# Reordering head pairs, early outputs and the first local block of a transformer layer on eight cores

## The chip, the cores and the metric

The kernel runs on one Trainium2 chip, the same program on its 8 cores, one batch element of 2048 tokens on each; the cores exchange nothing. A core has TensorE (PE, matmuls, with its weight loads PEld), VectorE (DVE), ScalarE (ACT), GpSimd (POOL) and SyncE (SP), which issues most DMAs. Each engine works through its own list of instructions in order and waits on semaphores. The time is that of the slowest core, in microseconds of device time. The kernel before took 2106.87 us (median of 3 runs, 2105.96 to 2112.31).

## What is computed

The reference has two stages, for each batch element:

```
def _L0_attn_ref(x, ...):                    # 16 heads of 64, 2048 tokens, 1024 wide
    scores = einsum(q, k) * rel_emb[clip(abs(i - j), 0, 16)]
    scores = where(causal, -inf, scores); attn = softmax(scores / 8)
    return (attn @ v) @ Wo + bo
def _layer(x, ...):                          # twice
    q, k, v = split(shift_token(x) @ wqkv)   # 8 heads of 64
    q, k = rotary_xpos(l2norm(q) * qs, l2norm(k) * ks)
    x = x + local_attention(q, k, v) @ wo    # windows of 512: own and previous
    a, g = split(layernorm(shift_token(x)) @ w1 + b1)
    x = x + (a * gelu(g)) @ w2 + b2
x = layernorm(x + attn(x)); x = layernorm(x + two layers)
```

The first stage is called dense here. Its output, normed, is x1; the two layers work on blocks of 512 tokens.

## The kernel before

**Dense stage.** The 16 heads are worked as 8 pairs p. A pair has four rows of queries, qt = 0 to 3, of 512 tokens each. A row is a sum over keys, cut into units: 3, 7, 11 and 15 of them for qt 0 to 3, so 36 a pair and 288 in all, numbered n. A unit is U (scores on PE, L629), an exponential on ACT (L1190, into one of seven buffers), for units near the diagonal a table on DVE (L952) and a mask on POOL, and X (context on PE, L648). At the end of a row comes CD: two Ln and an Exp on ACT (L1199, L1201) and two products on DVE (L963), before the next row may use the context bank. Between the units PE gets other work: the projections DQ, DK, DV of the next pair (L583, L587), and near the end of the stage what follows.

**Outputs of the dense stage.** OP (L715) multiplies 128 tokens (a chunk, 16 of them) of the context by half of Wo, 8 matmuls; two OPs a chunk, 32 in all. It needs the row of its chunk done in all 8 pairs. DVE adds the result to x (L1039; the first 12 OPs at L1037), takes statistics (L1047, L1050, L1055: L1S and L1N), ACT norms the chunk (L1257: L1A), SP stores it (L1594: L1O). What DVE adds to must have been loaded (LDA and LDS, SP, L1541, L1543, L1586) and the bias bo added by a DMA that accumulates, issued by POOL (AB, L1425). Chunks 0 to 11 lie in three buffers X; chunks 12 to 15 in four staging buffers S3, which are free only when the first block's rotation is over (`u` of step 7) and the last exponential is done. DVE waits once for AB of chunks 6 to 11 together:

```
e.wait_ge(*(k.s.ld_bo0.at(5) if t.i < 6 else k.s.ld_bo1.at(11)))
```

OPs from number 12 on use four PSUM banks (the two of the scores) in turn, so the fifth waits for DVE on the first. The weights of the feed-forward part overlie Wo and are loaded after the last OP.

**A local block n** (8: four blocks in two layers): TH transposes 512 tokens (L738), V (L752) and QK (L764, 8 of them) project, NR (two matmuls, L772 and L776, POOL L1483 and L1488, DVE L1073 and L1078, ACT L1283 and L1285) rotates and norms, QN (L1087) scales; then for each of 4 head pairs S (scores, L792), an exponential (L1305), a mask on POOL (L1499), AV (L810), CN on DVE (L1096 to L1107); then WO (L825, 8 of them, DVE L1115), XS (SP copies, L1639 to L1648), ST (L1121 to L1124), RS (ACT), AP (L1131, L1133), TN (transposes, L738). Then the feed-forward slots F of the block run (L854, L875), and beside them the next local block. From the first F on, PE has 8 times 65 slots of such work.

**The order** is one list for all engines: `timeline()` gives each step a position in slots, and each engine takes the steps that concern it, sorted by position. One dense unit is one slot. `FIRST_LOCAL` is where block 0 begins. AB, OP, LDS, LDA have positions of their own. Nothing else decides the order; a step that comes too soon waits and holds up what stands behind it on its engine.

Of the kernel before, what the change touches and what calls it, by code (L numbers as in the profile page):

```python
# [254 lines left out]
NU = len(UNITS)  # L255
NG = 8 * NU
D0 = -400
ROW_GAP = 3.0
FIRST_LOCAL = D0 + 7 * NU + 21.3
# [17 lines left out]
def timeline():  # L277
# [23 lines left out]
    for n in range(NG):  # L301
        u = UNITS[n % NU]
# [12 lines left out]
    for p in range(1, 8):  # L315
# [25 lines left out]
    for ch in range(12):  # L341
        put(D0 + 4 * NU + 30 + 8 * ch if ch < 6 else start + 28.3 + 0.6 * (ch - 6), "AB", 0, ch)
    for j in range(4):
        put(start + 25, "LDS", 0, 12 + j)
        put(start + 34.3 + 0.6 * j, "AB", 0, 12 + j)
    for ch in range(16):
        for dh in range(2):
            g = 2 * ch + dh
            if ch < 4:
                at = D0 + 7 * NU + 9.5 + 1.0 * g  # L350
            elif ch < 6:
                at = D0 + 7 * NU + 22 + 2 * (g - 8)
# [9 lines left out]
    put(start + 57.2, "LDB", 0)  # L362
    put(3 * PHASE + 2, "LDB", 4)
    for n in range(8):
        base = PHASE * (n - 1) if n else FIRST_LOCAL
        early = base - PHASE if n else D0 + 7 * NU + 4
# [70 lines left out]
EARLY_OUT = 12  # L437

# [395 lines left out]
def tensor_ffn_in(k, e, v, n, s, u, part):  # L834
    if part == 0:
# [108 lines left out]
def vector_near(k, e, v, n):  # L944
    u = UNITS[n % NU]
# [805 lines left out]
```

## Time and profile before

| what | value |
|---|---|
| median of 3 runs | 2106.87 us |
| profiled execution | 2115.3 us |
| its span (slowest core, 7) | 2113.7 us |
| spans of the 8 cores | 2081.8 to 2113.7 us |
| PE busy | 1898.5 us, 90% |
| dense units on PE | 68.4 to 565.1 us |
| block 0 after that, to the first F | 565.1 to 690.25 us |
| feed-forward slots | 690.25 us to the end |

The profiled execution took 1.6 us more than its span. Times in the rows are from the start of the span of core 7. A row of a timeline merges neighbouring instructions of one line; in brackets stands how long the engine had nothing to do before it and whose end it waited for.

### The profile page before, as it was taken

How to read it: one execution, taken by the hardware profiler on the slowest of the kernel's cores; microseconds unless marked ns; L12 is line 12 of the kernel's file. 1: busy time of each engine (PE TensorE's matmuls, PEld its weight loads, DVE VectorE, ACT ScalarE, POOL GpSimd, SP SyncE). 2: the span in 40 equal slices, each digit the busy share in tenths (PEclk: the TensorE clock that was granted, in tenths of full speed). 3: DMA queues.
4: the chain of work that ended last, by engine and by line, in shares of the span. 5: the costliest groups of instructions: out<-in, count | busy, mean ns of one | idle time of the engine just before them, and what ended most of it. 6: DMA issues, size and time to landing. Idle time of an engine off the chain costs nothing.

```text
span 2113.7 us, 30518 instructions; the slowest of 8 cores (2081.8 to 2113.7 us)
## 1 busy us (share of the span) xinstructions
PE 1898.5 (90%) x9336; PEld 810.8 (38%) x9336; DVE 897.9 (42%) x1488; ACT 1009.7 (48%) x1233; POOL 577.8 (27%) x615
## 2 busy tenths in 40 slices
PE   6899898888867999999989999999998999999996
PEld 2333332223323434443443444444344344434442
DVE  2444444344457053425415343542544534354422
ACT  0477777787533355237235614713733471473310
POOL 3333333432340243223124312221312332131200
PEclk9999999998977789999999999999999999999998
DMA  9233636633474656976885755457447445634752
GB/s 130 51 61 60 99 75 117 109 72 95 130 159 152 172 135 139 203 200 170 205 197 165 190 189 179 150 179 206 129 139 224 135 140 168 200 96 119 206 151 99
DMA packets 118382, 306.14 MB, mean 145 GB/s; under 512 B 15698, under 2 KB 20562, under 8 KB 115508
## 3 DMA queue, kind: packets, MB, share of 16 engines
q1 hardware_dynamic: 105156, 232.22, 34.6%
q0 software_dynamic: 13072, 71.97, 21.5%
q8 instruction: 84, 1.38, 0.3%
q14 instruction: 70, 0.57, 0.1%
HBM read 325.75 MB, written 67.63 MB: 186 GB/s over the span
## 4 chain that ended last, share of the span: by engine, by line
PE 70%; ACT 9%; DVE 7%; issue 6%; DMA 5%; SPq 1%; POOL 1%; ACTq 0%; DVEq 0%; POOLq 0%
PE PS L854 23%; PE PS L875 10%; PE PS L648 6%; PE PS L764 6%; PE PS L629 4%; PE PS L587 4%; PE PS L810 3%; PE PS L752 3%; PE PS L825 3%; DMA M<-wfB 2%; ACT M L1190 2%; PE PS L738 2%; PE PS L583 2%; PE PS L715 2%; PE PS L792 2%
## 5 line engine op out<-in xcount | busy, mean ns | idle before, releaser
L854 PE MATMUL PS<-M 128*128 128x512 bf16 (+1 forms) x2752 | 666.6, 386 | 15.0 <-DMA M<-wfB 9.6
L854 PEld LDWEIGHTS PS<-M 128*128 128x128 bf16 (+1 forms) x2752 | 261.0, 100 | 327.4 <-issue 77.8
L1190 ACT ACTIVATE M<-PS,DS 128x1024 bf16<-128x1024 f32 (+1 forms) x288 | 296.7, 1063 | 102.5 <-DVE PS L952 74.8
L875 PE MATMUL PS<-M 128*128 128x512 bf16 (+1 forms) x1408 | 341.8, 382 | 0.0
L1142 DVE SCALAR_TENSOR_TENSOR M<-PS,COL,M 128x512 bf16<-128x512 f32 (+1 forms) x176 | 131.1, 748 | 375.0 <-PE PS L854 280.5
L1499 POOL TENSOR_TENSOR M<-M,MSK 128x256 bf16<-128x256 bf16 (+1 forms) x152 | 140.3, 923 | 321.9 <-ACT M L1305 321.5
L1305 ACT ACTIVATE M<-PS,LMX 128x1024 bf16<-128x1024 f32 (+3 forms) x152 | 158.7, 1044 | 120.7 <-PE PS L792 120.2
L875 PEld LDWEIGHTS PS<-M 128*128 128x128 bf16 (+1 forms) x1408 | 136.6, 98 | 168.3 <-issue 32.9
L1483 POOL TENSOR_TENSOR M<-M 128x512 bf16<-128x512 bf16 x64 | 66.5, 1038 | 382.2 <-DVE M L1062 315.9
L648 PE MATMUL PS<-M 128*128 128x512 bf16 (+3 forms) x640 | 166.6, 364 | 3.8 <-POOL M L1408 2.2
L587 PE MATMUL PS<-M 128*128 128x512 bf16 x512 | 143.7, 390 | 25.6 <-DMA M<-xB 20.0
L1510 POOL TENSOR_TENSOR M<-M 128x1024 f32<-128x1024 f32 x32 | 74.2, 2347 | 306.5 <-DVE M L1133 258.3
L629 PE MATMUL PS<-M 64*128 64x512 bf16 (+7 forms) x880 | 113.4, 310 | 45.4 <-ACT M L1190 44.4
L1337 ACT ACTIVATE M<-PS,COL 128x512 f32<-128x512 f32 (+1 forms) x176 | 114.1, 685 | 70.8 <-PE PS L854 69.7
L764 PE MATMUL PS<-M 128*128 128x512 bf16 x512 | 126.7, 391 | 5.6 <-DVE M L1073 4.6
L738 PE MATMUL PS<-EYE,M 128*128 128x128 f32 x512 | 83.6, 291 | 41.8 <-DVE M L1133 30.6
L1311 ACT ACTIVATE RSL<-MVL,DS 128x4 f32<-128x4 f32 x8 | 2.4, 297 | 241.7 <-DVE MVL L1124 241.7
L1158 DVE TENSOR_TENSOR M<-M,PS 128x512 f32<-128x512 f32 x64 | 42.1, 688 | 135.0 <-PE PS L875 135.0
L629 PEld LDWEIGHTS PS<-M 64*128 64x128 bf16 x880 | 34.0, 94 | 162.6 <-issue 162.4
L1062 DVE CAST M<-PS 128x512 bf16<-128x512 f32 x64 | 44.3, 692 | 119.6 <-PE PS L764 119.6
L792 PE MATMUL PS<-M 64*128 64x512 bf16 (+1 forms) x448 | 58.1, 307 | 40.4 <-ACT M L1305 40.1
L738 PEld LDWEIGHTS PS<-EYE,M 128*128 128x128 f32 x512 | 66.3, 150 | 72.8 <-issue 55.3
(109 smaller groups left out, 2190.6 us busy)
## 6 DMA issues: line engine op xcount, KB each, us to landing
M<-wfB SPq DMA_DIRECT2D x520, 256.0 KB, 3.3
wfB<-wfH POOLq DMA_DIRECT2D x64, 512.0 KB, 7.7
M<-wlB SPq DMA_DIRECT2D x64, 512.0 KB, 4.4
wlB<-wlH POOLq DMA_DIRECT2D x16, 512.0 KB, 6.0
M<-boH POOLq DMA_DIRECT2D x16, 512.0 KB, 10.9
M<-TrigH SPq DMA_DIRECT2D x8, 1024.0 KB, 7.2
x1spill<-M SPq DMA_DIRECT2D x16, 512.0 KB, 2.7
xmid<-M SPq DMA_DIRECT2D x16, 512.0 KB, 5.5
```

The source lines that it names most:

```text
L587: mm = e.matmul(k.gbank(g), w, v.XB[:, c, 512 * t.i:512 * t.i + 512], start=c == 0, stop=c == 7)
L629: mm = e.matmul(s[:, 512 * h + lo:512 * h + hi], v.K[p % 2][rows, 128 * piece.c:128 * piece.c + 128], q[rows, at:at + hi - lo], start=True ...
L648: mm = e.matmul(k.bank(2, h)[:, piece.q:piece.q + piece.hi - piece.lo], v.V[p // 4][:, piece.c, p % 4, 64 * h:64 * h + 128], v.A[:, n % 7, ...
L738: mm = e.transpose(k.gbank(g)[:, 128 * i:128 * i + 128], src, k.EYE[:, :])
L764: mm = e.matmul(k.gbank(g), w[:, c, side, :], v.HT[:, c, tok:tok + 512], start=c == 0, stop=c == 7)
L854: mm = e.matmul(out, w[:, c, 0:rows], v.HN[n % 2][:, c, :], start=c == 0, stop=c == 7)
L875: mm = e.matmul(k.bank(i // 2, i % 2), v.MC[0:rows, kk, 128 * i:128 * i + 128], w[0:rows, kk % 2, :], start=kk == 0, stop=kk == 21)
L1142: e.scalar_tensor_tensor(v.MC[0:rows, kk, :], k.bank(in_bank(u) // 2, in_bank(u) % 2)[0:rows, :], k.COL[0:rows, n // 4, kk:kk + 1], v.G[kk ...
L1190: e.activation(v.A[:, n % 7, :, lo:512], s[:, :, lo:512], AF.Exp, bias=v.bias[p % 2][:, u.qt:u.qt + 1]).then_inc(*k.s.prob.tick(n))
L1305: e.activation(a[:, :, lo:hi], k.ps[2][:, :].rearrange("p (h t) -> p h t", h=2)[:, :, lo:hi], AF.Exp, bias=k.LMX[:, 4 + l:5 + l], scale=8. ...
L1337: e.activation(v.G[kk % 2][lo:hi, :], k.bank(in_bank(u) // 2, in_bank(u) % 2)[lo:hi, :], AF.Gelu, bias=k.COL[lo:hi, n // 4, 22 + kk:23 + k ...
L1499: e.tensor_tensor(a, a, mask, op=ALU.mult).then_inc(*k.s.smask.tick(q))
```

## The change

Four edits, all to positions and to the numbers that follow from them. (1) Pair 6 and pair 7 are no longer worked one after the other. Their rows come as (6, 3), (6, 0), (6, 2), (7, 0), (6, 1), (7, 1), (7, 2), (7, 3), first the pair and then qt. Row (7, 0), the last that chunks 0 to 3 need, ends with unit 247 instead of 254. (2) The projections of pair 7 are spread over 28 slots instead of 33. (3) Block 0 begins at slot 261.2 of the dense stage instead of 273.3; its TH steps stand 0.6 slots apart instead of 1, its QK steps 2 apart instead of 1, and its scores keep their place (290.9 against 292.0). (4) Chunks 12 to 14 are loaded and put out first, then 6 to 10, then 11 and 15, which come after WO; SP loads three of the staged chunks ahead of the last rows of X.

```
+def dense_order():
+    out = [(p, u) for p in range(6) for u in UNITS]
+    for p, qt in ((6, 3), (6, 0), (6, 2), (7, 0), (6, 1), (7, 1), (7, 2), (7, 3)):
+        out += [(p, u) for u in UNITS if u.qt == qt]
+    return out
-FIRST_LOCAL = D0 + 7 * NU + 21.3
+FIRST_LOCAL = D0 + 6 * NU + 45.2
...
-        span = weight[NU * (p - 1):NU * (p - 1) + 33]
+        slots = 28 if p == 7 else 33
+        span = weight[NU * (p - 1):NU * (p - 1) + slots]
...
-        put(D0 + 4 * NU + 30 + 8 * ch if ch < 6 else start + 28.3 + 0.6 * (ch - 6), "AB", 0, ch)
-    for j in range(4):
-        put(start + 25, "LDS", 0, 12 + j)
-        put(start + 34.3 + 0.6 * j, "AB", 0, 12 + j)
+        put(D0 + 4 * NU + 26 + 7 * ch if ch < 6 else start + 41 + 0.6 * (ch - 6), "AB", 0, ch)
+    for j in range(3):
+        put(start + 28.6, "LDS", 0, 12 + j)
+        put(start + 30.6 + 0.6 * j, "AB", 0, 12 + j)
+    put(ended + 0.3, "LDS", 0, 15)
+    put(start + 45, "AB", 0, 15)
...
             if ch < 4:
-                at = D0 + 7 * NU + 9.5 + 1.0 * g
+                at = D0 + 6 * NU + 36.3 + 0.8 * g
...
-                at = start + 33 + g - 12
+                at = start + (62.6 + 0.9 * (g - 22) if ch == 11 else 64.4 + 0.9 * (g - 30))
...
+LATE_OUT = [2 * t.i + t.j for t in TIMELINE if t.kind == "OP" and 2 * t.i + t.j >= EARLY_OUT]
+OUT_NO = {i: q for q, i in enumerate(LATE_OUT)}
...
-        e.wait_ge(*k.s.opr.at(i - 4))
+        e.wait_ge(*k.s.opr.at(LATE_OUT[OUT_NO[i] - 4]))
...
-        e.wait_ge(*k.s.op.at(31))
+        e.wait_ge(*k.s.op.at(LATE_OUT[-1]))
```

The other lines make each wait follow the new order (`ORDER`, `FIRST_OF`, `LAST_OF`). No instruction's shape changes. The line numbers of the new kernel are 24 higher from OP on: OP is L739, QK L788, NR L796 and L800, S L816, AV L834, WO L849, U L653, X L672, AB L1449, the mask of the scores L1523.

**PE at the end of the dense stage.** Before, from the third QK step on (L764 QK, L772 and L776 NR, L648 the last units' context, L792 S):

```order
L764 MATMUL PS<-M 128x512 x8
L772 MATMUL PS<-M,PRM 128x512
L776 MATMUL PS<-M,PRM 128x512
L648 MATMUL PS<-M 128x512 x2
L764 MATMUL PS<-M 128x512 x8
L648 MATMUL PS<-M 128x512 x2
L764 MATMUL PS<-M 128x512 x8
L764 MATMUL PS<-M 128x512 x8
L772 MATMUL PS<-M,PRM 128x512
L776 MATMUL PS<-M,PRM 128x512
L764 MATMUL PS<-M 128x512 x8
L792 MATMUL PS<-M 128x512 x2
```

In the new kernel, from the NR of the third step to the last context:

```order
L788 MATMUL PS<-M 128x512 x8
L653 MATMUL PS<-M 128x512 x2
L796 MATMUL PS<-M,PRM 128x512
L800 MATMUL PS<-M,PRM 128x512
L672 MATMUL PS<-M 128x512 x2
L653 MATMUL PS<-M 128x512 x2
L672 MATMUL PS<-M 128x256 x2
L788 MATMUL PS<-M 128x512 x8
L653 MATMUL PS<-M 128x512 x2
L796 MATMUL PS<-M,PRM 128x512
L800 MATMUL PS<-M,PRM 128x512
L672 MATMUL PS<-M 128x512 x2
```

Before, four of the eight QK steps and six of the eight NR steps stood behind the last context product; now QK and NR steps are spaced out between units, and all of them stand ahead of it.

**PE behind the dense stage.** Before, S of the first pair end and the first OPs follow after AV of the second pair (L715 OP):

```order
L792 MATMUL PS<-M 128x384 x2
L792 MATMUL PS<-M 128x256 x2
L792 MATMUL PS<-M 128x128 x2
L792 MATMUL PS<-M 128x512 x2
L715 MATMUL PS<-M 128x512 x8
L792 MATMUL PS<-M 128x384 x2
L715 MATMUL PS<-M 128x512 x8
L792 MATMUL PS<-M 128x256 x2
L715 MATMUL PS<-M 128x512 x16
L792 MATMUL PS<-M 128x128 x2
L715 MATMUL PS<-M 128x512 x16
```

Now, from the first S on (L739 OP; the first two OPs are those of chunk 12):

```order
L816 MATMUL PS<-M 128x512 x2
L816 MATMUL PS<-M 128x384 x2
L816 MATMUL PS<-M 128x256 x2
L816 MATMUL PS<-M 128x128 x2
L739 MATMUL PS<-M 128x512 x16
L816 MATMUL PS<-M 128x512 x2
L739 MATMUL PS<-M 128x512 x8
L816 MATMUL PS<-M 128x384 x2
L739 MATMUL PS<-M 128x512 x8
L816 MATMUL PS<-M 128x256 x2
```

Left out in both are the eight rows of AV of one pair. The first OP behind the dense stage stood behind AV of the second pair, and stands ahead of AV of the first now.

**POOL, where it issues AB** (L1425 before, L1449 now; L1499 before, L1523 now, the masks of the scores):

```order
L1499 TENSOR_TENSOR M<-M,MSK 128x2x128 x5
L1425 DMA M<-boH 128x1024
L1499 TENSOR_TENSOR M<-M,MSK 128x2x128
L1425 DMA M<-boH 128x1024 x2
L1499 TENSOR_TENSOR M<-M,MSK 128x2x128
L1425 DMA M<-boH 128x1024 x3
L1499 TENSOR_TENSOR M<-M,MSK 128x2x128 x2
L1425 DMA M<-boH 128x1024 x2
L1499 TENSOR_TENSOR M<-M,MSK 128x2x128
L1425 DMA M<-boH 128x1024 x2
```

```order
L1523 TENSOR_TENSOR M<-M,MSK 128x2x128
L1449 DMA M<-boH 128x1024 x2
L1523 TENSOR_TENSOR M<-M,MSK 128x2x128
L1449 DMA M<-boH 128x1024
L1523 TENSOR_TENSOR M<-M,MSK 128x2x128 x5
L1449 DMA M<-boH 128x1024
L1523 TENSOR_TENSOR M<-M,MSK 128x2x128
L1449 DMA M<-boH 128x1024 x2
L1523 TENSOR_TENSOR M<-M,MSK 128x2x128
L1449 DMA M<-boH 128x1024 x3
L1523 TENSOR_TENSOR M<-M,MSK 128x2x128
L1449 DMA M<-boH 128x1024
```

Before, the first AB stood behind six masks and was chunk 6's. Now AB of chunks 12 and 13 stands behind the first mask, that of chunk 14 behind the second, and the first AB of chunks 6 to 11 behind seven.

## Rows read from the trace of the kernel before

**Rows 1.** the page: busy time, share of the span, instructions

```profile
PE 1898.5 (90%) x9336; PEld 810.8 (38%) x9336; DVE 897.9 (42%) x1488; ACT 1009.7 (48%) x1233; POOL 577.8 (27%) x615
```

**Rows 2.** busy time by stretch (start:end, length, PE, PEld, DVE, ACT, POOL, PEclk, DMA share, GB/s)

```profile
476.00:565.00 89.00, 75.48 (x378) 30.18 (x378) 35.46 (x66) 60.51 (x81) 19.86 (x24) 0.88 0.30 88
565.00:589.00 24.00, 13.55 (x51) 4.53 (x49) 17.11 (x23) 11.55 (x17) 12.37 (x12) 0.92 0.56 169
589.00:603.00 14.00, 5.40 (x22) 1.98 (x23) 7.21 (x12) 6.65 (x9) 7.72 (x12) 0.50 0.65 171
603.00:619.00 16.00, 10.06 (x46) 4.16 (x44) 3.97 (x8) 1.59 (x2) 7.50 (x10) 0.82 1.06 205
619.00:667.00 48.00, 46.60 (x184) 18.86 (x184) 39.42 (x76) 16.77 (x31) 3.33 (x5) 0.81 0.43 130
667.00:681.00 14.00, 0.00 (x0) 0.00 (x0) 12.04 (x26) 3.37 (x6) 0.00 (x0) 0.58 0.86 264
```

**Rows 3.** PE timeline (start, us, line, tiles, count, idle before it and releaser)

```profile
560.67 0.38 PE L776 MATMUL PS<-M,PRM 128*128 128x512 bf16 x1 [0.83 <-DVE M L1062]
...
564.49 0.59 PE L648 MATMUL PS<-M 128*128 128x512 bf16 x2
564.92 1.91 PE L764 MATMUL PS<-M 128*128 128x512 bf16 x8
...
575.31 3.37 PE L764 MATMUL PS<-M 128*128 128x512 bf16 x8 [2.73 <-DVE M L1073]
...
597.73 0.40 PE L792 MATMUL PS<-M 64*128 64x256 bf16 x2 [1.15 <-ACT M L1305]
...
609.27 3.63 PE L715 MATMUL PS<-M 128*128 128x512 bf16 x16
...
662.60 2.28 PE L825 MATMUL PS<-M 128*128 128x512 bf16 x8
...
681.12 1.94 PE L738 MATMUL PS<-EYE,M 128*128 128x128 f32 x8 [14.14 <-DVE M L1133]
...
699.78 0.72 PE L738 MATMUL PS<-EYE,M 128*128 128x128 f32 x4 [3.07 <-ACT M L1266]
```

**Rows 4.** waits, 565 to 700 us: who for whom, us in total, times, longest

```profile
DVE M L1039 <- DMA M<-boH: 10.4, 1, 10.4
...
ACT M L1283 <- PE PS L776: 5.1, 2, 2.9
```

**Rows 5.** POOL timeline, the first AB; then landing of all AB (L1425)

```profile
598.35 0.90 POOL L1425 DMA_DIRECT2D M<-boH  x1
...
DMA to landing us min/median/max: 6.5/13.3/17.4
```

**Rows 6.** ACT timeline (one row), then DVE's

```profile
567.66 0.63 ACT L1201 ACTIVATE M<-M 128x512 f32<-128x512 f32 x1
...
571.98 1.41 DVE L963 TENSOR_TENSOR M<-PS,M 64x512 bf16<-64x512 f32 x2
...
633.24 0.69 DVE L1039 TENSOR_TENSOR M<-M,PS 128x512 f32<-128x512 f32 x1
...
635.54 0.14 DVE L1055 SCALAR_TENSOR_TENSOR NM<-MV,RS 128x1 f32<-128x1 f32 x1
...
669.54 0.69 DVE L1121 BATCH_NORM_STATS2 STL<-M 128x6 f32<-128x512 f32 x1
...
677.13 0.55 DVE L1131 TENSOR_SCALAR M<-M,MVL,RSL 128x512 f32<-128x512 f32 x1 [0.80 <-ACT RSL L1314]
```

**Rows 7.** landing of the staged chunks' loads (L1586)

```profile
DMA to landing us min/median/max: 5.2/7.2/8.5
```

**Rows 8.** DMA queues: 598 to 603 us (packets, MB, share), then 603 to 619

```profile
q0 software_dynamic: 71, 0.29, 55.2%
q1 hardware_dynamic: 253, 0.89, 46.3%
...
q0 software_dynamic: 894, 3.27, 106.0%
```

More of the change, by code:

```diff
@@ L256 @@
 NG = 8 * NU
+def dense_order():
[3 more added lines that the diff above has]
+    return out
+ORDER = dense_order()
+FIRST_OF = [min(n for n in range(NG) if ORDER[n][0] == p) for p in range(8)]
+LAST_OF = [max(n for n in range(NG) if ORDER[n][0] == p) for p in range(8)]
 D0 = -400
 ROW_GAP = 3.0
-FIRST_LOCAL = D0 + 7 * NU + 21.3
+FIRST_LOCAL = D0 + 6 * NU + 45.2
 def woven(p):
@@ L301, in timeline @@
     for n in range(NG):
-        u = UNITS[n % NU]
+        u = ORDER[n][1]
         put(D0 + n, "U", n)
@@ L322, in timeline @@
                 items += [(item, part) for part in range(4 if item[0] in ("DQ", "DK", "DV") else 1)]
-        span = weight[NU * (p - 1):NU * (p - 1) + 33]
-        filled = [sum(span[0:j]) / sum(span) for j in range(34)]
+        slots = 28 if p == 7 else 33
+        span = weight[NU * (p - 1):NU * (p - 1) + slots]
+        filled = [sum(span[0:j]) / sum(span) for j in range(slots + 1)]
         for i, entry in enumerate(items):
@@ L328, in timeline @@
                 share = i / len(items)
-                j = max(j for j in range(33) if filled[j] <= share)
+                j = max(j for j in range(slots) if filled[j] <= share)
                 at = base + 0.55 + j + (share - filled[j]) / (filled[j + 1] - filled[j])
@@ L369, in timeline @@
         put(early + (52.6 if n else 0), "LDW", n, 2)
-        for j, at in ((3, 11.5), (4, 11.6), (5, 13.5), (6, 15.5), (7, 17.5)):
+        for j, at in ((3, 11.5), (4, 11.6), (5, 13.5), (6, 15.5), (7, 17.5)) if n else ((3, 9.6), (4, 9.7), (5, 12.5), (6, 16.5), (7, 20.5)):
             put(base + at, "LDW", n, j)
-        put(base - 8 if n else D0 + 7 * NU + 1, "TRIG", n)
+        put(base - 8 if n else D0 + 6 * NU + 30, "TRIG", n)
         put(base, "COL", n)
         for d in range(8):
-            put(base + 0.3 + d, "TH", n, d)
+            put(base + 0.3 + (d if n else 0.6 * d), "TH", n, d)
         for i in range(4):
-            put(base + 8.3 + i, "V", n, i)
+            put(base + (8.3 if n else 5.5) + i, "V", n, i)
         for j in range(8):
-            put(base + 12.3 + j, "QK", n, j)
-            put(base + 14.8 + j, "NR", n, j)
-            put(base + 16.6 + j, "QN", n, j)
+            at = base + (12.3 + j if n else 9.7 + 2 * j)
+            put(at, "QK", n, j)
+            put(at + 2.5, "NR", n, j)
+            put(at + 4.3, "QN", n, j)
+        if n == 0:
+            base += 11
         tiles = len(score_tiles(n % 4))
@@ L613, in tensor_scores @@
 def tensor_scores(k, e, v, n):
-    p, u = n // NU, UNITS[n % NU]
+    p, u = ORDER[n]
     s = k.ps[n % 2]
-    if n % NU == 0:
+    if n == FIRST_OF[p]:
         e.wait_ge(*k.s.freed_v.at(number("DQ", p, 3)))
@@ L635, in tensor_context @@
 def tensor_context(k, e, v, n):
-    p, u = n // NU, UNITS[n % NU]
-    if n % (4 * NU) == 0:
+    p, u = ORDER[n]
+    if n in (FIRST_OF[0], FIRST_OF[4]):
         e.wait_ge(*k.s.dones.at(p // 4))
@@ L640, in tensor_context @@
     if u.first and n > 0:
-        e.wait_ge(*k.s.norm.at(p if u.qt else p - 1, u.qt - 1 if u.qt else 3, 1))
+        e.wait_ge(*k.s.norm.at(ORDER[n - 1][0], ORDER[n - 1][1].qt, 1))
     if u.kind in ("far", "corner"):
@@ L698, in out_bank @@
     i = 2 * t.i + t.j
-    return k.gbank(BANK_NO[t]) if i < EARLY_OUT else k.bank(i % 4 // 2, i % 2)
+    return k.gbank(BANK_NO[t]) if i < EARLY_OUT else k.bank(OUT_NO[i] % 4 // 2, OUT_NO[i] % 2)
 def tensor_out(k, e, v, t):
@@ L944, in vector_near @@
 def vector_near(k, e, v, n):
-    u = UNITS[n % NU]
+    u = ORDER[n][1]
     if u.kind == "far":
@@ L1178, in scalar_prob @@
 def scalar_prob(k, e, v, n):
-    p, u = n // NU, UNITS[n % NU]
+    p, u = ORDER[n]
     lo = 256 if u.kind == "d2" else 0
-    if n % NU == 0:
+    if n == FIRST_OF[p]:
         e.wait_ge(*k.s.biasd.at(p))
```

26 lines of the change are left out of this document (15 added, 11 removed).

## The prediction

> **What bounds the kernel now.** I read the page first: PE is busy 90% of the span [rows 1]. From the first F step on nothing of the change is in the way, PE has the same 520 slots, and what comes sooner there comes sooner at the end. So the question is when the first F step starts, which is 690.25 us before. The busy times by stretch came next [rows 2]. In the last 89 us of the dense stage PE works 75.5 of 89. Then it works 13.6 of 24, 5.4 of 14, 10.1 of 16, 46.6 of 48 and 0 of 14 us. Of the 116 us between the last context product (it ends at 565.1) and TN (681.12) [rows 3] some 40 are idle, and these can be won. The reader is to see three causes. The QK and NR steps of block 0 go one after another, each waiting for DVE: 2.73 us ahead of the sixth [rows 3]. DVE stands still for 10.4 us for the bias DMAs (AB) of chunks 6 to 11 [rows 4], and PE, which has four banks for OP, stops behind it. At the end nothing is left for PE while DVE works off statistics and norms: 14.14 us ahead of TN [rows 3].
>
> Let t be the time since the last context product; before, AB let DVE go at t = 53.9 (619.0 less 565.1) and TN came at t = 116.0.
>
> **The dense stage gets longer.** Four QK and six NR steps move in front of the last context product. Eight matmuls take 1.8 us back to back (3.63 for 16, [rows 3]), so 7.2 us; an NR is two single matmuls of 0.38 that overlap, some 0.45, so 2.7. That is 10 us of PE. Is it hidden? In the last 89 us 13.5 are idle [rows 2], but most of these lie at ends of rows, where the order of rows gives as many as before, and at places without other work; so at best some 8 us vanish there. On the other side each of the eight NR steps may wait on PE for DVE to free a bank as the one at 560.67 does, 0.83 us [rows 3]: 6.6 us, where two such waits (1.7) are there today. The rows (7, 0) and (6, 1) change only places; the projections of pair 7, closer together, leave some seven fewer units without other work, which at ACT's pace against PE's I hold equal to the new bank waits. I take +10, ends +2 and +15.
>
> **Behind it, up to AB.** The scores need the last CD: the Exp ends at t = 3.2 (568.3), the two products take 1.4, now without rotations in front of them on DVE [rows 6]; so S starts at 4.6. Four S at 1.55 (0.40 and 1.15 of waiting, [rows 3]) end near 10. Then come two OPs of chunk 12, 3.6 us at full clock, 6.8 at half (the granted clock is 0.50 in 589 to 603 after a stretch of little work, and the eight matmuls at 575.31 took 3.37 us, [rows 2, 3]); then one S, AV of the first pair (2.3 at most), two OPs and two S. The seventh mask, behind which the first AB of chunks 6 to 11 stands on POOL, is done at t = 22 to 26; I take 23. From the first AB to DVE's release it took 20.6 us (598.35 to 619.0, [rows 4, 5]): AB then has DVE go at t = 43 to 44, against 53.9. The six are now issued over some 10 us, since masks stand between them, but the four others that ran beside them are gone from the queue but one. I take -10.5; ends -17 (landing 13.3 us after the issue, the median of [rows 5]) and -3.
>
> Meanwhile chunks 12 to 14 must be ready. Their loads are issued at t = 0, land in 5.2 to 8.5 us [rows 7] and their AB in 6.5 at best [rows 5], so DVE adds the first at t = 15 to 20. PE's fifth OP stands at about t = 21 and finds its bank free or waits 2 us. The 3 MB of the last rows of X are loaded at the same time. In 598 to 603 us the accumulating DMAs of POOL's queue had 55% of the engines and the loads of SP's 46% [rows 8], so each slows the other to half, and none waits for the other to end. The Trainium skill, "DMA: Bandwidth & Descriptors", in its section on queues, rings and completion order, says that each DMA engine goes round the queues it has work for, packet by packet; the row agrees. Were it first come first served, the AB of chunk 12 would stand behind all 3 MB and the fifth OP would wait some 5 us more.
>
> **From AB to TN.** Before, 62.1 us (619.0 to 681.1). Gone from it are three chunks: a chunk costs DVE the second add, statistics and shift, 633.24 to 635.68, and the first add of 0.69, so 3.1 us [rows 6], 9.4 for three; it costs PE two OPs of 2.27 at the clock of 0.81 that core 7 had (1.8 at full clock), 11 to 13.6 for three. Both engines were near full in 619 to 667 (46.6 and 39.4 of 48, [rows 2]), so some 11 us go. WO loses its cover: three OPs stood ahead of it, behind the last AV, and three between its steps; now PE waits for the last CN with nothing to do, some 6 us lost again. Three of the four last OPs (chunks 11 and 15) lie behind WO, 6 us of PE in the 14 us that are idle today; but on DVE two adds and one chunk's statistics more stand among ST, which begins at 669.54, ends shortly before 677.13 and is what AP and TN wait for [rows 6], so 3 us come back. -11 + 6 - 6 + 3 = -8, to which 1 to 2 come from the clock. I take -9.5; ends -3 (all of DVE's work in series) and -15.
>
> **Behind TN.** The load of b2 waits for the store of chunk 15, and the additions on POOL after it hold ACT and then PE, 3.07 us at 699.78 [rows 3]. Chunk 15 is again the last, normed about as long before TN as today: 0, ends -3 and +4. The feed-forward weights wait for the last OP, which now ends some 12 us before TN against 14: 0.
>
> **Sum.** +10 - 10.5 - 9.5 = -10. The profiled execution would go from 2115.3 (span 2113.7 and 1.6 around it) to 2105; it lies 8.4 us over the median of 2106.87, so the median goes to 2097.
>
> **Rivals.**
> (a) PE's idle time in the dense stage takes up the moved steps. For it: 13.5 idle us [rows 2]. Against it: before the last context product PE is nearly full, as the rows at 564.49 and 564.92 follow without a gap [rows 3]. Then +2 in place of +10, and the median 2089.
> (b) AB still decides when DVE begins with chunks 6 to 11, and WO without cover and the longer tail give back the rest: -3 and -6 in place of -10.5 and -9.5. For it: six AB moved 3.27 MB in 16 us with the engines full [rows 8], and masks now stand between them. Then +10 - 9 = +1, 2108.
> (c) Slower: in the dense stage an NR stands in ACT's list between exponentials, and ACT waits for PE's second product each time, as it did twice behind the dense stage for 5.1 us in all [rows 4]. While it waits no exponential runs and PE has no unit to do. Eight times 2.5 is 20 us, in place of the bank waits; +10 + 20 - 20 = +10, 2117. It decides from half of that on. Against it: steps are two slots apart, so that POOL's square is done before NR's turn.
> (d) The change does not do what it says, since OP of chunks 0 to 3 or TH waits for a norm and block 0 starts no sooner: then QK and NR lie behind the dense stage as today and only the order of the chunks acts, about -3, 2104. Against it: L1A of chunk 3 has three slots before TH.
>
> **How the numbers follow.** Forecast 0.52, (a) 0.15, (b) 0.17, (c) 0.12, (d) 0.04. A measurement of this kernel tells 0.3%, 6.3 us, from no change: faster is under 2100.5, slower over 2113.2. The forecast has its own range 2087 to 2105 and falls under 2100.5 with 0.8 of its weight: 0.42; with (a), and a little of (b) and (d), faster is 0.62. Within: 0.10 of the forecast, 0.13 of (b), 0.03 of (d), 0.02 of (c): 0.27 in round numbers. Slower: 0.11, most of (c). The range reaches from (a) with more from AB, 2083, to past (b), 2110.
>
> **What would show it.** The last context product ends 8 to 12 us later, near 575; no idle of over 2 us between QK and NR steps; L1039's wait for `boH` ends 43 us behind it, not 54; PE idle 10 to 13 us ahead of TN, with WO's first step waiting for DVE; TN 95 to 97 us behind the last context product, near 671; the first F step near 680. ACT waits of 2 us for NR inside the dense stage would prove (c). It is wrong if TN comes later than 675 or sooner than 662.

## The result, and the profile after

The changed kernel is slower. Its median is 2116.57 us (9 runs); against runs of the kernel before on the same chips the ratio is 1.0041, with an interval of 1.0031 to 1.0050, some 8.7 us. In some executions the cores of one die or of both run up to 12% longer at a lower granted clock, as in one of these nine, and the ratios leave these out. The forecast was 2097 us, 10 us faster. In the profiled execution the first F step starts at 700.51 us on core 7, where it started at 690.25. The spans of core 7 differ by less, 2117.5 against 2113.7 us: from the first F step to the end it took 1417.0 us against 1423.5 before, at a mean granted clock of 0.965 against 0.958.

The busy times of the page, to be read against [rows 1]:

```profile
PE 1891.2 (89%) x9336; PEld 808.7 (38%) x9336; DVE 898.0 (42%) x1488; ACT 1010.7 (48%) x1233; POOL 582.0 (27%) x615
```

The same 9336 matmuls, and no more busy time. The 10 us are idle time, and lie before the first F step. By stretch (start:end, length, PE, PEld, DVE, ACT, POOL with counts, PEclk, DMA share, GB/s), after:

```profile
460.00:582.00 122.00, 100.71 (x502) 38.95 (x500) 58.72 (x102) 84.06 (x111) 38.91 (x38) 0.90 0.33 89
582.00:599.00 17.00, 9.66 (x39) 3.79 (x40) 2.07 (x3) 6.40 (x9) 5.85 (x8) 0.70 0.87 228
599.00:619.00 20.00, 16.11 (x65) 6.18 (x63) 16.56 (x32) 8.82 (x14) 8.11 (x13) 0.83 0.89 242
619.00:633.00 14.00, 3.91 (x20) 1.50 (x18) 0.08 (x1) 0.69 (x1) 2.03 (x3) 0.75 1.06 229
633.20:691.50 58.30, 35.41 (x137) 13.75 (x137) 43.41 (x84) 15.70 (x28) 3.35 (x5) 0.76 0.38 125
```

and three stretches of the kernel before that answer to them and to which [rows 2] add the rest:

```profile
460.00:565.00 105.00, 89.13 (x448) 34.15 (x447) 38.98 (x76) 72.97 (x94) 22.14 (x27) 0.89 0.33 93
580.00:594.00 14.00, 5.47 (x24) 1.89 (x24) 10.47 (x15) 7.78 (x13) 7.76 (x8) 0.81 0.02 4
619.00:681.10 62.10, 46.60 (x184) 18.87 (x185) 51.47 (x102) 20.14 (x37) 3.33 (x5) 0.76 0.53 160
```

The reader is to see four things. The dense stage takes 16.4 us more. In 619 to 633 us the compute engines have next to no work (PE 3.9 of 14, DVE 0.08) and the DMA engines are full (1.06). Before, there was a stretch in which the DMA engines stood (0.02) while the compute engines worked. And after DVE's release for chunk 6 TN is only 3.8 us nearer (58.3 against 62.1).

PE's timeline after (start, us, line, tiles, count, idle before it and releaser): the last context product, the first OP after the release, WO, TN, the first F step. DVE's two releases by the bias additions (AB) stand in the next fence, POOL's AB (line L1449) and the mask (L1523) ahead of the first of chunks 6 to 11 in the third.

```profile
580.96 0.59 PE L672 MATMUL PS<-M 128*128 128x512 bf16 x2 [0.41 <-ACT M L1214]
...
634.07 3.57 PE L739 MATMUL PS<-M 128*128 128x512 bf16 x8 [11.15 <-DVE M L1063]
...
661.38 9.21 PE L849 MATMUL PS<-M 128*128 128x512 bf16 x28 [6.13 <-DVE M L1131]
...
691.47 1.94 PE L762 MATMUL PS<-EYE,M 128*128 128x128 f32 x8 [13.12 <-DVE M L1157]
...
700.51 1.02 PE L878 MATMUL PS<-M 128*128 128x512 bf16 x4 [1.23 <-ACT M L1349]
```

```profile
599.48 1.29 DVE L1063 TENSOR_TENSOR M<-M,PS 128x512 f32<-128x512 f32 x2 [13.72 <-DMA M<-boH]
...
633.23 1.28 DVE L1063 TENSOR_TENSOR M<-M,PS 128x512 f32<-128x512 f32 x2 [14.15 <-DMA M<-boH]
```

```profile
588.48 0.89 POOL L1449 DMA_DIRECT2D M<-boH  x1
...
609.78 0.67 POOL L1523 TENSOR_TENSOR M<-M,MSK 128x256 bf16<-128x256 bf16 x1 [4.97 <-ACT M L1329]
610.39 0.88 POOL L1449 DMA_DIRECT2D M<-boH  x1
```

ACT's rows ahead of that mask: RS and the shift (L1273, L1281) belong to the norm of chunk 12, L1329 are the exponentials.

```profile
602.57 0.29 ACT L1273 ACTIVATE RS<-MV,DS 128x1 f32<-128x1 f32 x1 [4.30 <-DVE MV L1074]
...
603.10 0.90 ACT L1329 ACTIVATE M<-PS,LMX 128x768 bf16<-128x768 f32 x1
607.83 1.24 ACT L1281 ACTIVATE M<-M,NM,RS 128x1024 f32<-128x1024 f32 x1 [3.83 <-DVE NM L1079]
608.97 0.67 ACT L1329 ACTIVATE M<-PS,LMX 128x512 bf16<-128x512 f32 x1
```

DVE now waits twice for bo, 27.9 us in all, where it waited once for 10.4 [rows 4]. With t the time since the last context product (it ends at 581.5), the release for chunk 12 comes at t = 18.0, that for chunk 6 at t = 51.7 against 53.9, and TN at t = 110.0 against 116.0: 6 us less instead of 20, behind a dense stage that is 16.4 us longer and not 10.

### The profile page after: what moved, and what is told of

It is laid out like the page before. It is cut to its first block, busy times and chain, and to the rows that moved or that the text cites. A ratio compares the mean times of both kernels' runs of the same rounds, so it can differ in the third digit from the quotient of the medians.

```text
span 2117.5 us, 30518 instructions; the slowest of 8 cores (2093.2 to 2117.5 us)
## 1 busy us (share of the span) xinstructions
PE 1891.2 (89%) x9336; PEld 808.7 (38%) x9336; DVE 898.0 (42%) x1488; ACT 1010.7 (48%) x1233; POOL 582.0 (27%) x615
## 4 chain that ended last, share of the span: by engine, by line
PE 69%; ACT 10%; DVE 8%; issue 6%; DMA 5%; POOL 1%; SPq 0%; ACTq 0%; DVEq 0%; POOLq 0%
PE PS L878 23%; PE PS L899 10%; PE PS L672 6%; PE PS L788 5%; PE PS L611 4%; PE PS L653 3%; PE PS L834 3%; PE PS L776 3%; PE PS L849 3%; DMA M<-wfB 2%; PE PS L607 2%; PE PS L762 2%; ACT M L1214 2%; PE PS L816 2%; ACT M L1223 2%
## 5 line engine op out<-in xcount | busy, mean ns | idle before, releaser
L1523 POOL TENSOR_TENSOR M<-M,MSK 128x256 bf16<-128x256 bf16 (+1 forms) x152 | 137.9, 909 | 336.5 <-ACT M L1329 336.0
L1329 ACT ACTIVATE M<-PS,LMX 128x1024 bf16<-128x1024 f32 (+3 forms) x152 | 158.8, 1045 | 117.3 <-PE PS L816 116.8
L672 PE MATMUL PS<-M 128*128 128x512 bf16 (+3 forms) x640 | 166.5, 364 | 4.0 <-POOL M L1432 1.6
L653 PE MATMUL PS<-M 64*128 64x512 bf16 (+7 forms) x880 | 112.6, 308 | 39.2 <-ACT M L1214 38.4
L762 PE MATMUL PS<-EYE,M 128*128 128x128 f32 x512 | 83.6, 291 | 45.8 <-DVE M L1157 32.8
L788 PE MATMUL PS<-M 128*128 128x512 bf16 x512 | 122.5, 380 | 1.1
L816 PE MATMUL PS<-M 64*128 64x512 bf16 (+1 forms) x448 | 57.7, 305 | 48.2 <-ACT M L1329 43.3
L762 PEld LDWEIGHTS PS<-EYE,M 128*128 128x128 f32 x512 | 66.2, 150 | 76.3 <-issue 59.2
L653 PEld LDWEIGHTS PS<-M 64*128 64x128 bf16 x880 | 33.8, 94 | 156.3 <-issue 156.1
L1349 ACT ACTIVATE M<-PS,COL 128x512 bf16<-128x512 f32 x64 | 49.8, 778 | 90.7 <-PE PS L762 90.3
## 6 DMA issues: line engine op xcount, KB each, us to landing
M<-boH POOLq DMA_DIRECT2D x16, 512.0 KB, 11.5
```

The source lines that it names most:

```text
L653: mm = e.matmul(s[:, 512 * h + lo:512 * h + hi], v.K[p % 2][rows, 128 * piece.c:128 * piece.c + 128], q[rows, at:at + hi - lo], start=True ...
L672: mm = e.matmul(k.bank(2, h)[:, piece.q:piece.q + piece.hi - piece.lo], v.V[p // 4][:, piece.c, p % 4, 64 * h:64 * h + 128], v.A[:, n % 7, ...
L762: mm = e.transpose(k.gbank(g)[:, 128 * i:128 * i + 128], src, k.EYE[:, :])
L788: mm = e.matmul(k.gbank(g), w[:, c, side, :], v.HT[:, c, tok:tok + 512], start=c == 0, stop=c == 7)
L1329: e.activation(a[:, :, lo:hi], k.ps[2][:, :].rearrange("p (h t) -> p h t", h=2)[:, :, lo:hi], AF.Exp, bias=k.LMX[:, 4 + l:5 + l], scale=8. ...
L1523: e.tensor_tensor(a, a, mask, op=ALU.mult).then_inc(*k.s.smask.tick(q))
```

## The experiments

The marks in this table are means over the eight cores of one profiled execution each (us). Within one execution the cores lie up to 9 us apart (TN of old_chunks_ab: 673.1 to 682.2), so a difference of 1 or 2 us between two means says little. "AB" is when POOL issues the first bias addition of chunks 6 to 11 on core 7, "release" when DVE is let go for chunk 6 (in no_bias: when it begins that chunk). The ratio is to runs of the kernel before on the same chip.

| kernel | last context product | AB (core 7) | release | TN | first F | ratio (95%) |
|---|---|---|---|---|---|---|
| before | 564.9 | 598.4 | 618.1 | 679.6 | 688.4 | 1 |
| after | 581.9 | 610.4 | 632.8 | 690.6 | 699.6 | 1.0041 (1.0031-1.0050) |
| chunks_only | 565.0 | 617.7 | 636.3 | 693.5 | 702.5 | 1.0067 (1.0054-1.0079) |
| old_chunks | 580.8 | 597.3 | 616.5 | 678.2 | 687.0 | 0.9991 (0.9982-1.0000) |
| rows_28 | 568.1 | 604.6 | 620.5 | 682.2 | 691.1 | 1.0014 (1.0004-1.0024) |
| late_store | 581.1 | 609.9 | 629.3 | 686.9 | 695.9 | 1.0037 (1.0023-1.0050) |
| after_early | 581.4 | 598.9 | 627.8 | 685.1 | 694.1 | 1.0031 (1.0012-1.0049) |
| no_bias | 581.1 | none | 615.5 | 673.6 | 682.7 | (2097.6 and 2098.3 us) |
| old_chunks_ab | 581.5 | 599.5 | 616.2 | 677.5 | 686.3 | 0.9981 (0.9971-0.9990) |
| old_chunks_six | 580.0 | 590.7 | 614.4 | 675.1 | 683.8 | 0.9957 (0.992-0.9995) |
| late_stage | 581.4 | 595.6 | 612.6 | 679.8 | 688.7 | 0.9983 (0.9974-0.9993) |
| before_ab | 564.0 | 591.3 | 615.1 | 675.9 | 684.6 | 0.9970 (0.9958-0.9981) |
| before_six | 564.0 | 591.0 | 615.9 | 676.6 | 685.4 | 0.9985 (0.9972-0.9998) |
| before_581 | 565.0 | 584.8 | 608.9 | 669.4 | 678.1 | 0.9949 (0.9932-0.9966) |

In after_early cores 4 and 5 reached the last context product 17 us behind the others and are left out of its means.

**Which part costs.** chunks_only is the kernel before with the new chunk order alone (12 to 14 first), its loads and additions included. old_chunks is the changed kernel with the old one, 6 to 15 (the lines that matter, shortened):

```
-            elif 12 <= ch < 15:  at = start + 35 + 1.2 * (g - 24)
-            elif ch < 11:        at = start + 44 + 1.3 * (g - 12)
-            else: at = start + (62.6 + ... if ch == 11 else 64.4 + ...)
+            else: at = start + 44 + g - 12
-        ... else start + 41 + 0.6 * (ch - 6), "AB"
+        ... else start + 39.3 + 0.6 * (ch - 6), "AB"
-        put(start + 28.6, "LDS", 0, 12 + j)        # ahead of LDA 1
+        put(start + 36, "LDS", 0, 12 + j)          # behind it
```

> Old order of rows and old begin of block 0; only the order of the chunks behind the dense stage is new (12 to 14 first, then 6 to 10, then 11 and 15 behind WO), with AB and loads to match. Theory (DMA work): the loads of 5.2 MB and ten AB fill the DMA engines, and putting three AB and three loads ahead of the other six makes DVE stop twice; DVE gets chunk 6 no sooner than before (53.9 us behind the last context product) and TN is 0 to 5 us later, ratio 1.000 to 1.003. Rival (outputs first are a gain by themselves): TN 5 us or more sooner, ratio under 0.998.

> The new kernel with the old order of the chunks (6 to 15 in turn, the last OP behind WO, loads of X ahead of the staged ones, AB at the same place behind the scores as before). Theory (DMA work): X then lands 15 us and not 27 us behind the last context product, DVE is let go for chunk 6 after 35 to 40 us instead of 51.7 and TN comes about 99 us behind the last context product instead of 110; the dense stage stays long (581), so the time is 9 to 13 us under the new kernel's, about that of before or a little under, ratio to before 0.996 to 1.000. Rival (chunk order does not matter, the dense stage is the whole loss): ratio 1.003 to 1.005 as for the new kernel.

From chunks_only, POOL's first AB of chunk 6 and DVE's release:

```profile
617.70 0.88 POOL L1443 DMA_DIRECT2D M<-boH  x1
...
639.34 1.28 DVE L1057 TENSOR_TENSOR M<-M,PS 128x512 f32<-128x512 f32 x2 [12.94 <-DMA M<-boH]
```

From old_chunks:

```profile
597.28 0.91 POOL L1443 DMA_DIRECT2D M<-boH  x1
...
617.24 1.29 DVE L1057 TENSOR_TENSOR M<-M,PS 128x512 f32<-128x512 f32 x2 [9.70 <-DMA M<-boH]
```

The chunk order, with the loads and additions that go with it, is the loss: alone it moves the first F step by +14.1 us; taken out of the changed kernel it gives back 12.6. Alone it cost more than the expectation on record allowed. Four kernels have one thing in common, read on core 7: from the first AB of the six to DVE's release it takes 20.6 us before, 22.8 after, 21.6 in chunks_only, 20.0 in old_chunks. The new order puts that first AB 13 to 19 us later. On POOL it stands behind a mask, the mask behind an exponential, and the exponential in ACT's list behind the norm of chunk 12, for which ACT waited 4.30 and 3.83 us (the rows above); that norm waits for DVE, and DVE for the AB of chunk 12. Without the new order t of the release falls to 35.7, against 53.1 before, and all of the 15.9 us that the dense stage takes more come back: old_chunks is a draw.

**The rows alone.** The kernel before with the new order of rows and the 28 slots of pair 7, block 0 where it was. With the 33 slots of before (rows_only) the new order of rows gives no result: it ends in a deadlock near unit 247, so the rows are priced only together with the 28 slots.

```
+    for p, qt in ((6, 3), (6, 0), (6, 2), (7, 0), (6, 1), (7, 1), (7, 2), (7, 3)):
+        slots = 28 if p == 7 else 33
 FIRST_LOCAL = D0 + 7 * NU + 21.3
```

> The kernel before with the new order of rows and the 28 slots for the projections of pair 7 alone: block 0 starts where it did, the bias additions and the chunks keep their old order. Theory A (the dense stage pays for the block's steps in it, some 7 to 10 us of the 16.4, and the rest is waits of these steps): the last context product ends 0 to 5 us later than before (565 to 570), the first F step 0 to 5 us later, ratio 1.000 to 1.002. Theory B (the order of rows itself, with pair 7's projections closer together, is what costs the dense stage its time): the last context product at 575 or later, ratio 1.004 or more.

The last context product comes 3.2 us later (mean of cores), the first F step 2.7. So of the 17 us of the changed kernel 3 are the price of the rows, and 12.7 to 13.8 come with the steps of block 0 that moved and the early outputs (OP, L739) that stand among them.

**Is it the time of issue or the megabytes?** From the last unit to the release the DMA engines moved, in the changed kernel and then in old_chunks:

```profile
DMA packets 3196, 11.93 MB, mean 229 GB/s; under 512 B 288, under 2 KB 288, under 8 KB 3193
```

```profile
DMA packets 2308, 8.67 MB, mean 241 GB/s; under 512 B 192, under 2 KB 192, under 8 KB 2308
```

Three edits of the changed kernel. late_store: the stores of chunks 12 to 14 wait for the six. after_early: X's loads first, AB of 12 to 14 behind the fourth mask, of 6 to 11 behind the fifth. no_bias leaves bo out of chunks 6 to 15.

```
late_store    +    if 12 <= ch < 15: e.wait_ge(*k.s.ld_bo1.at(11))
after_early   -    start + 41 + 0.6 * (ch - 6), "AB"
              +    start + 36.3 + 0.05 * (ch - 6), "AB"
              +    put(start + 34.7 + 0.05 * j, "AB", 0, 12 + j)
              -    put(start + 28.6, "LDS", 0, 12 + j)
              +    put(ended + 0.25, "LDS", 0, 12 + j)
no_bias       +    if t.i < 6: gpsimd_bias_rows(k, e, v, t.i)
```

> The changed kernel; only the three stores of chunks 12 to 14 (1.57 MB) wait until the bias additions of chunks 6 to 11 have landed. Theory A (from the last unit to DVE's release for chunk 6 the DMA engines are full, 11.9 MB in 47 us, and the megabytes ahead of the six decide): 1.57 MB at the 230 GB/s of that stretch are 6 to 7 us, so the release comes at 626 to 628 in place of 633.2 and the first F step 4 to 6 us sooner; ratio to before 1.001 to 1.003. Theory B (what counts is that POOL issues the six late, one mask after another, and that DVE stops twice): release within 2 us of 633, ratio 1.003 to 1.005.

> The changed kernel with its order of chunks (12 to 14 first), but X's loads ahead of the staged ones, the bias additions of 12 to 14 behind the fourth mask and those of 6 to 11 behind the fifth, in place of behind the seventh and later. Theory A (late issue costs only as far as the DMA engines stand less than full, and in 599 to 619 they were busy 0.89; the megabytes ahead stay the same): the release for chunk 6 comes 3 to 6 us sooner (627 to 630), and that for chunk 12 later (605 to 608); first F 0 to 5 us sooner, ratio 1.001 to 1.004. Theory B (the late place of the six additions is the whole loss): release at 620 or sooner, first F near the 687 of the old order of chunks, ratio below 1.000.

> The changed kernel without the bias additions of chunks 6 to 15 (bo is left out of these rows); DVE waits for the loads of x instead. It prices these DMAs. Theory A (the megabytes from the last unit on decide when DVE may begin): of the 11.9 MB of that stretch some 5 go, so DVE begins chunk 12 near 592 and chunk 6 before 612 in place of 633, as soon as PE and DVE get there, and the first F step comes 12 to 20 us sooner than the 699.6 of the changed kernel; ratio to before 0.994 to 0.998. Theory B (PE, ACT and DVE work in a line and the wait only hides their own): the first F step less than 8 us sooner, ratio above 1.000.

Of late_store, two stretches and the release:

```profile
599.00:619.00 20.00, 14.85 (x67) 5.86 (x66) 16.63 (x32) 9.09 (x15) 8.53 (x13) 0.91 0.74 161
619.00:630.00 11.00, 3.47 (x17) 1.29 (x15) 0.01 (x1) 0.43 (x1) 1.58 (x3) 0.83 1.00 185
...
629.99 1.28 DVE L1063 TENSOR_TENSOR M<-M,PS 128x512 f32<-128x512 f32 x2 [11.36 <-DMA M<-boH]
```

Of after_early, the first AB of the six, the release, and the stretches between:

```profile
598.86 5.65 POOL L1449 DMA_DIRECT2D M<-boH  x6
...
625.43 1.28 DVE L1063 TENSOR_TENSOR M<-M,PS 128x512 f32<-128x512 f32 x2 [4.49 <-DMA M<-boH]
...
586.00:602.00 16.00, 12.11 (x50) 4.68 (x50) 0.68 (x2) 3.62 (x5) 8.77 (x14) 0.75 1.03 282
602.00:625.00 23.00, 15.98 (x68) 6.21 (x68) 15.97 (x32) 9.43 (x15) 7.35 (x10) 0.85 1.06 243
```

Both matter, and neither theory stood alone. Without the stores it takes 19.3 us from the first AB of the six to the release in place of 22.2 (means of the eight cores), so the stores are worth some 3 us, half of the 6 to 7 expected. The shares go with that: part of the stores ran in a stretch that was not full, and without them its share falls from 0.89 to 0.74. In after_early the six were issued 9.5 us sooner and the release came 5.2 us sooner (means of the six cores; on core 7, 11.5 and 7.8): now the engines are full all the way (1.03, 1.06), and from issue to release it takes 26.6 us on core 7. no_bias shows the size of the whole: without the additions the first F step comes at 682.7, 16.9 us sooner than in the changed kernel, and 5.7 us sooner than before, with the same new chunk order. Even then DVE begins chunk 6 only at 615.5, t = 34.4, and not before 612 as expected; it waits for no DMA there, so the work of PE, ACT and DVE ahead of chunk 6 takes that long by itself.

**Filling the hole.** In the kernel before the DMA engines stand idle in 580 to 594 us, since the six AB stand behind the sixth mask although X's rows have landed at 580. old_chunks_ab issues the six behind the fourth mask and the other four behind the sixth; old_chunks_six leaves the four where they were; late_stage holds the staged chunks' loads back until the six have landed. before_ab and before_six do the first two to the kernel before. before_581 spreads the six between POOL's work from the first mask on:

```
 before_ab   -  start + 28.3 + 0.6 * (ch - 6), "AB"
             +  start + 23.7 + 0.05 * (ch - 6), "AB"
             -  put(start + 34.3 + 0.6 * j, "AB", 0, 12 + j)
             +  put(start + 28 + 0.05 * j, "AB", 0, 12 + j)
 before_six     the first of these two alone
 before_581  +  start + 18.75 + 0.6 * (ch - 6), "AB"
 all three   +  put(start + 17.75, "LDS", 0, 12 + j)
```

> As old_chunks, and AB of chunks 6 to 11 directly behind the fourth mask on POOL, those of 12 to 15 behind the sixth, the staged loads right behind those of X. Theory (DMA work): DVE is let go 2 to 5 us sooner than in old_chunks, ratio 0.994 to 0.998. Rival (POOL's masks behind AB delay AV and DVE is the bound from there): same as old_chunks or slower.

> New rows, early block 0, old order of chunks, bias additions of chunks 6 to 11 behind the fourth mask; the four staged chunks' loads (2.1 MB) wait until these six additions have landed, and their own additions follow the eleventh mask. Theory A (megabytes ahead of the six decide): 8.7 MB become about 6.4, so the release comes at t of 28 to 31 behind the last context product in place of 35.6, near 611, and the first F step 3 to 6 us sooner than the 686 to 687 of the same kernel without that wait; ratio 0.994 to 0.998. Theory B (PE and DVE are the bound by then, or chunk 12 now waits for its late load): the first F step is not sooner, ratio 0.998 or more.

> The kernel before (old rows, old first block, old order of chunks), with the bias additions of chunks 6 to 11 issued behind the fourth mask, those of 12 to 15 behind the sixth, and the staged chunks' loads right behind X's, as in the best variant so far. Theory A (before, the DMA engines stand idle for 12 us because the additions are issued late, and filling that hole is worth as much there): the last context product stays near 565, DVE is released 5 to 9 us sooner than 619.0, the first F step 3 to 7 us sooner, ratio 0.996 to 0.999. Theory B (only an earlier block gains, since PE's old place of work is the limit): release may come sooner but the first F step stays within 2 us, ratio 0.999 to 1.001.

> The kernel before with the bias additions of chunks 6 to 11 issued behind the fourth mask and the staged loads behind X's, but the additions of 12 to 15 where they were (behind the tenth mask): POOL doesn't hold masks for staged loads, for which PE stood idle 8.8 us. Theory A: with the masks free PE does the second pair's context product and the OPs 5 us sooner, DVE is released at 611 to 615, limited by the six additions, first F 682 to 685 against 684.6 (mean of cores) with all ten early; ratio 0.995 to 0.997. Theory B (the idle time of PE there costs nothing): the same as with all ten early, 0.997.

> New rows and early block 0 with the old order of chunks; bias additions of 6 to 11 behind the fourth mask, staged loads behind X's, the additions of 12 to 15 at their old place. If the early block is worth anything once the additions are early, the first F step comes at 681 to 684 (mean of cores), sooner than the kernel before with the same edit, ratio 0.993 to 0.996. If the DMA bytes behind the last unit decide, its 12.7 us in the dense stage are not given back: first F 685 to 688, ratio 0.997 to 0.999.

> The kernel before with the bias additions of chunks 6 to 11 spread between POOL's work from the first mask on (near 581, when X's loads have just landed), the staged loads behind X's, the additions of 12 to 15 at their old place. With the six behind the fourth mask the DMA engines stood at 0.34 in 580 to 595 and at 1.06 in 595 to 613. Theory A (the additions are a DMA job of 15 to 18 us that begins when X has landed, and its end decides when DVE begins chunk 6): the hole is filled, the release comes 8 to 14 us sooner than the mean of 616 (602 to 608), or DVE gets to the chunk later than the additions land; the first F step comes 3 to 9 us sooner than the 685.4 of that kernel, ratio to before 0.992 to 0.996. Theory B (from 600 on PE's place of the fifth OP and the scores decide, the additions only hide behind them): the wait for bo vanishes but the first F step stays within 2 us of 685, ratio 0.997 to 0.999.

before_six: the first AB, the release, and the two stretches around the first AB.

```profile
591.00 5.34 POOL L1425 DMA_DIRECT2D M<-boH  x6
...
613.10 1.28 DVE L1039 TENSOR_TENSOR M<-M,PS 128x512 f32<-128x512 f32 x2 [7.97 <-DMA M<-boH]
...
580.00:595.00 15.00, 6.37 (x26) 2.13 (x24) 10.65 (x15) 7.79 (x11) 10.17 (x14) 0.70 0.34 114
595.00:613.00 18.00, 12.28 (x52) 4.88 (x52) 6.32 (x12) 3.91 (x6) 9.37 (x13) 0.78 1.06 216
```

The same of before_581:

```profile
584.84 0.90 POOL L1425 DMA_DIRECT2D M<-boH  x1
...
609.44 1.28 DVE L1039 TENSOR_TENSOR M<-M,PS 128x512 f32<-128x512 f32 x2 [0.76 <-DMA M<-boH]
...
580.00:595.00 15.00, 5.99 (x26) 1.92 (x24) 11.67 (x16) 8.48 (x13) 12.23 (x14) 0.82 0.56 115
595.00:613.00 18.00, 14.42 (x59) 5.88 (x60) 11.26 (x20) 6.01 (x9) 7.67 (x12) 0.67 0.93 233
```

In before_581 DVE no longer waits for bo (0.76 us where it waited 10.37), and the first F step comes 10.4 us sooner than before: 0.9949, the lowest ratio here, though it rests on three executions and its interval overlaps that of old_chunks_six. Its release came at 608.9, 1 us past the expected range, and DVE gets there only as the additions land; the first F step came within the 3 to 9 us expected (7.3 sooner than before_six, from which only the place of the six additions differs). It beats both given kernels with the old rows, the old block 0 and the old chunk order, by the place of six instructions and the staged loads.

Three expectations fell. In old_chunks_ab the release came 0.3 us sooner than in old_chunks, not 2 to 5. Behind the early block there is hardly a hole to fill: X's last rows can be loaded only when the last row of the dense stage is done, and on core 7 of old_chunks they land at 596.4, 0.9 us ahead of the first AB. In old_chunks_ab, behind the fourth mask, POOL had to wait for them, and the six went out 2.2 us later on that core:

```profile
599.52 5.34 POOL L1443 DMA_DIRECT2D M<-boH  x6 [4.42 <-DMA M<-xN]
```

In before_six the masks set free by leaving the four additions later gained nothing that can be seen (0.9985 against 0.9970, first F 685.4 against 684.6); this fits a PE that waited for them while DVE waited for bo anyway. In late_stage the release came sooner, at t = 31.2 as expected, yet the first F step did not:

```profile
619.23 0.88 POOL L1443 DMA_DIRECT2D M<-boH  x1 [5.97 <-DMA M<-xN]
...
PE PS L828 <- POOL M L1517: 10.2, 2, 6.3
...
630.19 0.69 DVE L1057 TENSOR_TENSOR M<-M,PS 128x512 f32<-128x512 f32 x1 [6.68 <-PE PS L733]
```

The AB of chunk 12 waits 5.97 us on POOL for the late load, masks stand behind it, PE's context product waits 6.3 us for a mask, and DVE 6.68 us for PE: the stretch from release to TN is 67.2 us, against 61.3 in old_chunks_ab.

Whether the early block is worth anything once the additions are early stays open: old_chunks_six came into the range expected for that (683.8, 0.9957), but against before_six it is 683.8 to 685.4 in first F, and the intervals of the ratio overlap. before_581, without the early block, comes to 678.1.

## Why the prediction was wrong

**The dense stage, +10: mis-sized, +16.4, past its own range.** PE's busy time from 460 us to the last context product rose by 11.6 us (100.71 against 89.13), near the 9.9 of moved steps. But the idle time there rose too, from 15.9 to 21.3, where the step let the idle time absorb up to 8 and took bank waits as compensated. The waits from 460 on that bear on this, after (who for whom, us, times, longest):

```profile
PE PS L653 <- ACT M L1214: 6.5, 5, 2.2
...
PE PS L800 <- DVE M L1086: 3.5, 5, 1.9
...
PE PS L739 <- DVE M L987: 3.3, 1, 3.3
PE PS L762 <- ACT M L1290: 2.8, 4, 1.7
...
ACT M L1307 <- PE PS L800: 2.2, 1, 2.2
PE PS L762 <- ACT M L1281: 1.6, 1, 1.6
...
PE PS L800 <- DVE M L1061: 0.9, 1, 0.9
PE PS L739 <- DVE M L1097: 0.8, 1, 0.8
```

and before:

```profile
PE PS L629 <- ACT M L1190: 10.5, 9, 2.4
...
PE PS L738 <- ACT M L1266: 1.7, 2, 1.4
PE PS L776 <- DVE M L1062: 1.7, 2, 0.8
```

The units' own waits for exponentials (L653, L629 before) did fall, by 4.0 us. NR's second product (L800, L776 before) waits 4.4 us in place of 1.7, the transposes (L762, L738) 4.4 in place of 1.7, and the OP products (L739) 4.1 in place of none: +9.5, net +5.5. The range of this step (+2 to +15) was too low by 1.4; what it had wrong is that the new waits of PE would be made up for by waits that go. ACT stood for NR once, for 2.2 us, so rival (c), in which it would stand eight times, is not what made the kernel slower.

**Up to AB, -10.5: came to -2.2, past its range of -17 to -3; this is the step that failed.** S at t = 4.6 was right (4.4), and chunk 12's add at 15 to 20 too (18.0). The first AB of the six came at t = 28.9, not 23: the mask that it stands behind came 5.9 us late, and ACT's two waits for the norm of chunk 12 (4.30 and 3.83 us) stand right in front of it. The scores for that mask were ready on PE at 604.4, and their exponential began at 608.97, when the norm was done. The mask is not the whole of the 5.9, though: AB of chunk 6 waits for the last 2 MB of X too, and these landed at 608.5, t = 27.0, so with the mask at t = 23 the first AB would still have come some 4 us late. And from there to the release it took 22.8 us, not 20.6. That is 8 of the 8.3 us missed. I had drawn the mask's place by adding up PE's work, not by following who releases whom, and had left X's load, now behind the staged ones, out of it: the release for chunk 12 had itself become a link of the chain to the release for chunk 6. With the two in line, the DMA engines also move bo for three chunks ahead of the six and three stores beside them. This is rival (b), that AB still decides, which I gave 0.17 and priced at -3, near the -2.2 that came. Its reason, additions that take longer with masks between them, covers only 2.2 of the 8; the late first AB it did not foresee.

The staged chunks' AB did not wait for X's 3 MB, but X's loads came in later. X's last 2 MB, which landed 14.6 us after their issue before, took this long after:

```profile
DMA to landing us min/median/max: 23.6/23.6/23.6
```

They landed at 608.5 us, 1.9 ahead of the first AB. The Trainium skill, "DMA: Bandwidth & Descriptors", section "Queues, rings and completion order", has each DMA engine go round the queues it has work for. The trace agrees: the addition for chunk 12, issued at 588.48 on POOL's queue, had landed when DVE was let go at 599.48, while the 2 MB issued at 584.90 on SP's queue, 3.6 us earlier, took until 608.5. The growth from 14.6 to 23.6 us has two causes that no run separates, the additions beside the load and the 1.5 MB of staged loads ahead of it in SP's own queue.

**From AB to TN, -9.5: came to -3.9.** DVE's busy time between the two fell by 8.1 us (51.47 to 43.41), which is the three chunks (9.4 forecast). Its idle time rose from 10.6 to 14.9, since WO waits without cover (6.13 us, forecast 6), and DVE then for WO's products. The sum took 11 us off for the three chunks, by PE's work; DVE, the busier of the two, had only 8 to give, and 4.3 us of new idle time took half of that back. This lies inside the step's range (-3 to -15), near its small end. In all kernels with the new order the stretch is 57.2 to 57.8 us (mean of cores), in those with the old one 60.6 to 61.7 (late_stage apart): a gain of 4, whatever else is changed.

**Behind TN, 0:** +0.2 in the mean of cores (9.0 against 8.8). PE idle ahead of TN was 13.12, as forecast.

The sum then reads +16.4 - 2.2 - 3.9 = +10.3, the shift of TN (691.47 against 681.12). The sign that the forecast named for being wrong, TN later than 675 us, is there by 16 us. The ratio says 8.7 us. Rival (b) with the dense stage as it was and its own -9 for the rest gives 2106.87 + 16.4 - 9 = 2114.3, near the 2116.57 measured, though no rival on record had put the two together. Rival (c) had 2117, but by waits of ACT that did not come.

What stays open: why NR's second product waits 1.91 us once and 0.4 elsewhere, and how much of the dense stage's idle time another spacing of the moved steps would take back. No run changed that spacing.

## What to carry to other kernels

Where work waits for a DMA chain, look first for the stretch in which the DMA engines stand idle although the data of the next transfer is there: issuing six additions up to 13.5 us sooner gained the 10 us that the rebuilt schedule was forecast to bring. Where the data lands just ahead of the issue, as behind the early block, there is hardly such a stretch, and the like edit let DVE go only 0.3 us sooner (old_chunks_ab) or 2.1 (old_chunks_six). A wait that looks long (10.4 us) is not shortened by starting its consumers sooner or by giving them other work that hangs on the same queue: then there are two waits in line. And before an estimate says that a step comes sooner, follow its chain of releasers back to one that doesn't itself wait for what has just been moved.

## What the runs showed of the hardware

Six additions of bo (512 KB each) took 20.0 to 22.8 us on core 7 from the first issue to the release in before, old_chunks, chunks_only and after, 22.1 in before_six and 26.6 in after_early, where other additions and loads ran beside them. The record gives 205 GB/s (before, 603 to 619 us) and 216 GB/s (before_six, 595 to 613 us) at a DMA share of 1.06. Loads alone moved 262 GB/s (before, 566 to 580 us) and 325 GB/s (late_store, 582 to 588 us), both at a share of 0.89. I had taken the additions for a queue that shares the engines and not for the thing that fills them. Stores of 1.57 MB beside the additions cost some 3 us, not the 7 that their bytes by the mean rate come to.
